# A third attention layer rewritten as one pipeline, with a diagonal product ahead of its sines, and filler products in the first attention layer

### What is the reference?

```
def qrt_damping(x):
    return jnp.sin(C1 * x) * jnp.exp(-(x * x) / PHI) + jnp.cos(C2 * x)

def ttt_filter(scores):
    int_scores = (jnp.abs(scores) * PHI_INT).astype(jnp.int32)
    mod9 = int_scores % 9
    chaos = (mod9 == 0) | (mod9 == 3) | (mod9 == 6)
    penalty = jnp.where(chaos, jnp.float32(PHI_INV), jnp.float32(1.0))
    return scores * penalty

scores = jnp.einsum('bhqd,bhkd->bhqk', q, k) / jnp.float32(math.sqrt(D_K))
scores = ttt_filter(scores)
attn = jax.nn.softmax(scores, axis=-1)
attn = attn * qrt_damping(attn)
ctx = jnp.einsum('bhqk,bhkd->bhqd', attn, v)
return ctx.transpose(0, 2, 1, 3).reshape(B, S, D_LATTICE) @ Wo + bo
```

### What was edited?

Three things change in `attn3`, one in `attn1`.

1. **Turning ahead of the sines.** The exponentials stay unnormalised in a buffer `e`. VectorE makes a diagonal matrix of the reciprocals times the turns for each of the four heads (`diagonal`, 82x328), and eight products of `e` (stationary) with this diagonal turn and normalise at once (`turn_scaled`). VectorE copies the result from banks 4 and 5 into `z` (`copy_scaled`); this takes the place of stage 7. All that follows is done on turned weights, so `turn_weights`, `copy_turned` and the buffer `aT` go.
2. **Values stationary.** `weigh` now holds 64 columns of the values stationary and streams the 82 columns of the turned weights; heads of even and odd number write the lower and upper 64 partitions of a bank, in turn. ScalarE copies a tile's sums out (`copy_out`), and `turn_out` turns them back with a doubled identity (`ident2`, 64 columns more in the parameters) and adds the bias, six tiles ahead of the last `weigh`, two behind it. `add_out` runs twice instead of eight times.
3. **One pipeline.** The stages are cut anew: stage 1 now takes scores, filter and maxima of twelve steps, stage 2 of the other four beside the sines of the first eight, stage 3 is the softmax and argument of the second eight, stage 4 their sines and output. The comparison of the filter is written so that subtracting one falls away; `thirds` works in place.
4. **Fillers.** In `attn1`, `keep_busy` issues products whose result nobody reads: 4 of 512 columns ahead of the first scores, 12 behind them, and one of 240 columns in every four heads.

```diff
+def keep_busy(pe, w, out, n, start=True):
+    rows, cols = out.shape
+    constant = w.full["narrow_rest"]
+    for _ in range(n):
+        pe.matmul(out, constant[:, 0:rows], constant[:, 128:128 + cols], start=start, stop=start)
...
+            keep_busy(pe, w, ps[4], 4)
             scores(0)
+            keep_busy(pe, w, ps[4], 12)
...
+                        if hd % 4 == 1:
+                            keep_busy(pe, w, ps[4 + 2 * t + hd // 4][:, 272:BANK], 1)
...
-            def turn_weights(j):
+            def turn_scaled(j):
                 i = j % STEPS
-                pe.wait_ge(a_ready, j + 1)
+                pe.wait_ge(diag_ready, j + 1)
                 if j:
-                    pe.wait_ge(aT_ready, j)
+                    pe.wait_ge(z_ready, j)
...
-                            last = pe.transpose(ps[4 + par][0:TP, (2 * c + t) * TP:(2 * c + t + 1) * TP],
-                                                frac[:, i, par, c, t * TP:(t + 1) * TP], w.ident[0:TP, 0:TP])
+                            last = pe.matmul(ps[4 + par][0:TP, (2 * c + t) * TP:(2 * c + t + 1) * TP],
+                                             e[:, i, par, c, t * TP:(t + 1) * TP], diag[:, j % 2, 2 * par + c, :],
+                                             start=True, stop=True)
...
+                            last = pe.matmul(ps[6 + tile % 2][par * D:(par + 1) * D, 0:TP],
+                                             vals[:, 2 * (tile // 2) + t, hd * D:(hd + 1) * D],
+                                             frac[:, j % STEPS, par, c, t * TP:(t + 1) * TP],
...
+            def turn_out(first, bank, count):
+                pe.wait_ge(oT_ready, first + count)
+                for i in range(count):
+                    o = ps[bank][0:TP, i * D:(i + 1) * D]
                     pe.matmul(o, w.ones_row[:, 0:TP], w.a3_bo[:, :], start=True, stop=False)
+                    last = pe.matmul(o, oT[:, first + i, :], w.ident2[:, :], start=False, stop=True)
+                last.then_inc(out_ps, 1)
...
+            for i in range(STEPS):
+                if i < 2:
+                    scores(ALL - 2 + i)
+                weigh(i)
+            for i in range(STEPS):
+                turn_scaled(STEPS + i)
+            for i in range(STEPS):
+                weigh(STEPS + i)
+                if i == STEPS - 2:
+                    turn_out(0, 0, EARLY)
+            turn_out(EARLY, 1, NT - EARLY)
...
+            for i in range(STEPS + 2):
+                if i < STEPS:
+                    exponentials(STEPS + i)
+                if i < 2:
+                    copy_out(2 + i)
+                if i >= 2:
+                    damping(STEPS + i - 2)
...
+            for t in range(STEPS + 4):
+                floor(t)
+                if 2 <= t < STEPS + 2:
+                    recip(t - 2)
+                keep(t)
+                if 2 <= t < STEPS + 2:
+                    diagonal(t - 2)
+                filtering(t)
+                if t >= 4:
+                    whole_turns(t - 4)
+                peaks(t)
+                if 3 <= t < STEPS + 3:
+                    copy_scaled(t - 3)
+                shift(t)
+                if t >= 4:
+                    rest(t - 4)
...
+            for i in range(STEPS + 1):
+                if i < STEPS:
+                    recip(STEPS + i)
+                if i >= 1:
+                    copy_scaled(STEPS + i - 1)
+                if i < STEPS:
+                    diagonal(STEPS + i)
+                if i >= 1:
+                    square(STEPS + i - 1)
+                    whole_turns(STEPS + i - 1)
+                    rest(STEPS + i - 1)
```

More of the change, by code:

```diff
@@ L2368, in weigh @@
-                last.then_inc(used, 1)
+                if pair == 0 and tile >= 2:
+                    pe.wait_ge(oT_ready, tile - 1)
+                pe.wait_ge(a_ready, j + 1)
+                for c in range(2):
+                    for t in range(2):
+                        for par in range(2):
+                            hd = 2 * (2 * pair + c) + par
+                            last = pe.matmul(ps[6 + tile % 2][par * D:(par + 1) * D, 0:TP],
+                                             vals[:, 2 * (tile // 2) + t, hd * D:(hd + 1) * D],
+                                             frac[:, j % STEPS, par, c, t * TP:(t + 1) * TP],
+                                             start=(pair == 0 and c == 0 and t == 0), stop=(pair == 1 and c == 1 and t == 1))
@@ L2386, in _ @@
             pe.wait_ge(k_ready, 4)
-            for t in range(STEPS):
-                scores(t)
+            scores(0)
+            for t in range(STEPS + 2):
+                if t + 1 == STEPS:
+                    pe.wait_ge(q_ready, 4 * GROUPS)
+                    pe.wait_ge(k_ready, 4 * GROUPS)
+                scores(t + 1)
                 if t < 4:
@@ L2600, in times_weight @@
                 dve.tensor_tensor(flat(frac, i), flat(damp, i), flat(z, i), ALU.mult).then_inc(a_ready, 1)
-            for t in range(STEPS + 3):
-                for s, behind in ((8, 3), (0, 0), (4, 1), (2, 0), (5, 1), (6, 2), (1, 0), (10, 3), (7, 2), (3, 0)):
-                    if 0 <= t - behind < STEPS:
-                        stage(t - behind, s)
-                    if s == 0 and t < 4:
-                        for i in range(4 + t, 4 * GROUPS, 4):
-                            queries(i)
@@ L2637, in _ @@
-            add_out(NT - 1)
-            dve.wait_ge(o_read, NT)
+            for t in range(STEPS + 4):
[14 more added lines that the diff above has]
+                    rest(t - 4)
+                if t < 4:
+                    for i in range(4 + t, 4 * GROUPS, 4):
+                        queries(i)
@@ new lines, in _ @@
+            for i in range(STEPS + 2):
+                j = STEPS + 4 + i // 2
+                more = i % 2 == 0 and j < ALL
+                if more:
+                    floor(j)
+                if i < STEPS:
+                    product(i)
+                if more:
+                    keep(j)
+                if 1 <= i <= STEPS:
+                    sum_up(i - 1)
+                if more:
+                    filtering(j)
+                if i >= 2:
+                    times_weight(i - 2)
+                if more:
+                    peaks(j)
+                    shift(j)
```

286 lines of the change are left out of this document (128 added, 158 removed).

### What does the profiler show before the change?

The page is one execution under the profiler, slowest core; times in us unless marked ns, Lnnn a source line. Parts: engine busy times, 40 slices in busy tenths (PEclk is TensorE's granted clock), DMA queues, the critical chain, the costliest instruction groups (busy, mean ns, idle before and its releaser), DMA issues. The chain is left out here.

```text
span 1455.7 us, 18108 instructions
## 1 busy us (share of the span) xinstructions
PE 942.4 (65%) x6432; PEld 631.3 (43%) x6432; DVE 891.8 (61%) x2004; ACT 528.8 (36%) x1096; POOL 169.0 (12%) x200
## 2 busy tenths in 40 slices
PE   3785786783757663638657866867546776637366
PEld 1354275552445231537433432845324543226364
DVE  6864554756555667886468544557655565777944
ACT  1632121151403158675335213023223132776722
POOL 0531001020410000000105200010124000000010
PEclk7765765985866776555668668588768578655558
DMA  6000000000000000000000000000000000000000
GB/s 194 1 1 1 0 1 1 2 2 0 1 1 1 1 0 1 1 1 1 0 5 1 1 1 0 1 1 2 2 0 1 1 1 1 0 0 1 0 1 5
DMA packets 2998, 8.52 MB, mean 6 GB/s; under 512 B 1589, under 2 KB 1589, under 8 KB 2717
## 3 DMA queue, kind: packets, MB, share of 16 engines
q1 hardware_dynamic: 2910, 7.38, 1.7%
HBM read 7.04 MB, written 0.34 MB: 5 GB/s over the span
## 5 line engine op out<-in xcount | busy, mean ns | idle before, releaser
L2349 PE MATMUL banks<-p_embed,attn_frac 82*82 82x82 f32 x256 | 41.5, 343 | 106.6 <-DVE attn_frac L2600 82.4
L448 PE MATMUL banks<-p_embed,xn 82*64 82x82 f32 x112 | 21.1, 344 | 138.0 <-DVE xn L424 138.0
L436 POOL TENSOR_TENSOR ffn_sums<-ffn_sums,neg_half 82x4 f32<-82x4 f32 x28 | 27.7, 1003 | 480.8 <-DVE ffn_sums L421 480.8
L2349 PEld LDWEIGHTS banks<-p_embed,attn_frac 82*82 82x82 f32 x256 | 34.7, 190 | 110.7 <-DVE attn_frac L2600 83.8
L2366 PE MATMUL banks<-attn_vals,attn_aT 82*82 82x64 f32 x512 | 78.8, 348 | 0.0
L2366 PEld LDWEIGHTS banks<-attn_vals,attn_aT 82*82 82x82 f32 x512 | 74.3, 261 | 4.4 <-issue 2.5
L448 PEld LDWEIGHTS banks<-p_embed,xn 82*64 82x64 f32 x112 | 12.8, 159 | 144.9 <-DVE xn L424 144.9
L1603 ACT ACTIVATE ffn_probs<-banks 82x984 f32<-82x984 f32 x40 | 37.3, 982 | 99.4 <-PE banks L1484 99.4
L528 POOL TENSOR_TENSOR mamba_drive<-mamba_spread_b,mamba_dtx 128x328 f32<-128x328 f32 x64 | 57.1, 897 | 73.7 <-ACT mamba_spread_b L659 36.6
L2454 ACT ACTIVATE attn_z<-attn_z,attn_peak 82x164 f32<-82x164 f32 x128 | 53.4, 418 | 28.8 <-DVE attn_peak L2565 28.8
L816 DVE TENSOR_TENSOR_SCAN mamba_state<-banks,mamba_drive 128x328 f32<-128x328 f32 x64 | 53.4, 834 | 15.8 <-issue 8.6
(11 more groups left out here) (430 smaller groups left out, 2533.3 us busy)
## 6 DMA issues: line engine op xcount, KB each, us to landing
p_rest<-p_rest_dram SPq DMA_DIRECT2D x1, 2442.0 KB
low<-p_low_rest_dram SPq DMA_DIRECT2D x1, 1524.5 KB
patches<-p_patches_dram SPq DMA_DIRECT2D x3, 288.0 KB, 3.9
p_pairs<-p_pairs_dram SPq DMA_DIRECT2D x1, 514.0 KB
p_scan<-p_scan_dram SPq DMA_DIRECT2D x1, 419.5 KB
p_narrow_rest<-p_narrow_rest_dram SPq DMA_DIRECT2D x1, 381.0 KB
h<-p_text_dram SPq DMA_DIRECT2D x2, 164.0 KB
out_dram<-h SPq DMA_DIRECT2D x2, 164.0 KB
```

Source lines behind the costliest of these rows:

```text
L2349: last = pe.transpose(ps[4 + par][0:TP, (2 * c + t) * TP:(2 * c + t + 1) * TP], frac[:, i, par, c, t * TP:(t + 1) * TP], w.ident[0:TP, 0:TP])
```

### How fast was the old version?

| | us |
|---|---|
| median of 3 runs | 1449.69 (1448.69 to 1453.62) |
| the profiled execution, own time | 1457.52 |
| its span, first to last instruction | 1455.7 |
| third attention layer, first scores to last output, first pass | 174.6 (518.8 to 693.4) |
| the same, second pass | 174.7 (1228.9 to 1403.6) |
| mean granted TensorE clock | 0.686 of 2.4 GHz |

### What did the forecast say?

No engine was full over the span; list order, VectorE or TensorE bound the third layer's stages, TensorE at clock 0.50 the first layer. Median 1449.7 less 38 (third) and 20 (first) gave 1392 us, range 1364 to 1428.

### Faster or slower?

Faster: a run takes 3.0% less time than it did.

| | before | changed |
|---|---|---|
| median, us | 1449.19 (4 runs, 1448.08 to 1453.62) | 1406.65 (4 runs, 1402.58 to 1410.15) |
| profiled execution, us | 1457.52 | 1410.15 |
| first attention layer, by table loads, two passes | 66.2, 65.0 | 58.1, 58.2 |
| third attention layer, first scores to last addition, both passes | 174.6, 174.7 | 157.6, 157.6 |

The change made the kernel faster: ratio 0.970, 95% interval 0.9665 to 0.9734. The forecast of 1392 was 14.7 us too low, inside its range (1364 to 1428). "By table loads" is the time from ScalarE's load of its table ahead of a layer to the load in the next; the traces have 31 such loads each, and they cut the program into the same stretches.

A forecast was written before the change was run, and what follows sets the result against it.

The forecast's parts named there:

- 29.4 + 38.4 = 67.8: Third attention layer: stage 2 at 29.4 us, filled by VectorE's work, and stage 3 at 38.4 us.
- the way to the first copy of stage 3: Last two `weigh`, exponentials and first turning before stage 3's first copy: 6.0 us, bounds 4.6 to 7.5.
- The prices of turning: Third layer: eight diagonal products, 16 records, take 2.5 us at 1.2 GHz; bounds 1.25 and 4.6.
- the step (3.87 against 4.0): Stage 3 loop: copy 0.83, diagonal 0.45, turning 2.5 and signals 0.2 follow in turn, 4.0 us a step.
- the slower rival: Third layer: turning costs 4.6 us instead of 2.5, so the total is 1470 us; chance 0.05.
- the working took 5.9 us a step: Stage 1, four steps with values: 5.9 us each, with TensorE needing 7.5 at 1.2 GHz, 3.8 at 2.4.
- Six pairs of `turn_out` 3.5: Stage 4's end: six pairs of bias and turning back, four records of 0.147 us a pair, 3.5 us.
- 26 "with hand-overs": Stage 4: VectorE's 18.3 us, then the output's products, copy and addition, 26 us in all.
- a block's pitch about 6.2, four blocks: First attention layer: clock holds at 1.00, pitch falls from 8.89 to about 6.2 us, four blocks -10.8 us.
- the forecast's 58 us: Whole kernel: 38 us saved in two calls of the third layer, 20 in two of the first.
- A clock that falls in spite of the fillers: First attention layer: TensorE's clock falls anyway and fillers cost 10 us for two calls, total 1422; chance 0.25.
- 2.4 GHz in the third layer: Third attention layer: TensorE is granted 2.4 GHz since it idles less in stages 1 and 3, total 1364; chance 0.10.

The follow-up runs named there:

- a4: The changed kernel with only the 12 fillers behind the first scores, without the 4 ahead and the small ones; ratio 0.965 to the kernel before.
- d1: The changed kernel without the bias in turning back in the third attention layer; ratio 0.963 to the kernel before, stage 4 4.8 us shorter.
- a3: The changed kernel plus eight 512-column fillers ahead of the last block's products with the values in the first attention layer; ratio 0.962 to the kernel before.
- c3: c1 plus fillers in the third attention layer, placed to delay nothing; median 1370.14 us, ratio 0.945 to the kernel before.
- b4: The changed kernel plus 512-column fillers in stages 2 to 4 of the third attention layer; ratio 0.961 to the kernel before.
- a2: The changed kernel without the small 240-column fillers inside the first attention layer's blocks; ratio 0.971 to the kernel before.
- c1: The changed kernel with first-layer fillers only in TensorE's pauses and four third-layer tiles turned back before the ninth `weigh`; ratio 0.954 to the kernel before.

### Why was the forecast near, and where it missed?

**Stages 1 to 3 of the third layer.** From the table's load behind stage 1 to VectorE's first product of stage 4 it took 67.5 us (569.25 to 636.77), forecast 29.4 + 38.4 = 67.8. In part this is luck: stage 2 took 31.5 and not 29.4, and the way to the first copy of stage 3 took 4.3 and not 6.0. The prices of turning (2.53 against 2.5), `weigh` (1.36 against 1.4), the copy (0.84) and the step (3.87 against 4.0) stood. That a diagonal product is two records and a transpose one was read rightly from the earlier trace rows; with 2.53 us against the transposes' 1.15 the slower rival is out.

The Trainium skill ("TensorE: Matmul & The Clock Gate", Terms) gives transpose mode in float32 a factor of 4. The traces here give 2.2, 2.53 against 1.15, both at 1.2 GHz.

In stage 1 the working took 5.9 us a step between both clock levels. Where TensorE had 2.4 GHz through these steps (a4) a step took 5.17, which is VectorE's list; the changed kernel's own profile has 5.37, and 5.99 for the one in which the clock was 0.50. The stage grew by 1.4 us, forecast 2.7, and in most of the later runs not at all (59.3).

**Stage 4** failed in one term. "Six pairs of `turn_out` 3.5" was priced with 0.147 a record, from products of the values; a pair took 0.93 and not 0.59, 2.7 us over eight tiles. d1 shows that taking turns between the bias's one row and the turning's 128 rows makes it. The sum was short besides: its terms add up to 26.7, and the working put 26 "with hand-overs". From VectorE's first product to the last addition it was 29.4, and these two make the 3.4 us of difference. With stage 1 the layer gained 17.0 us a pass, forecast 18.9.

**The first layer** gained 8.0 and 6.8, forecast 10. The step that failed is "a block's pitch about 6.2, four blocks": up to the last block it was 5.83, but the last ran at 1.2 GHz, because the fillers close one of two long pauses. I had not looked at TensorE's wait for the banks ahead of the last block, which no scores cover. a3 shows it: with that pause filled, the layer is 3.6 us shorter. The "eight small fillers" of a block are four.

**The sum.** Of the forecast's 58 us the traces have 47.4: 4.0 are missing in the third layer, 5.2 in the first, 1.4 in the rest of the network. Another 5 are no part of the change: the profile of before was 8.3 us above its median, that of after 3.5.

**The rivals.** A clock that falls in spite of the fillers came about for one block in four. 2.4 GHz in the third layer did not come by itself; c3 shows that it takes fillers, and then pays.

**What stays argued.** No run takes back the turning ahead of the sines or the new cut of the stages alone. The layer's 17 us are their joint gain, read from the stretches: 1.4 more in the first, 27.7 less in the second, and 9.4 more in the last two together.

### What carries over to other kernels?

Look for every pause of TensorE in a stretch whose clock matters, not for the first one only, and fill exactly the pauses: fillers among TensorE's own work cost time (some 3 us a pass beside a4, the four leading ones counted in), and so do fillers ahead of what others wait for (3.9 us in b4). Price a product by a row with the same neighbours, not only the same shape. When a stage becomes a ring through one buffer, its step is the sum around the ring. Taking a station out of the ring or making one faster is worth what lies between that sum and the busiest engine's list.

### What was not expected?

TensorE's clock fell in a pause of 0.9 us in one pass and held in the matching pause of the other (a2); in the changed kernel it fell in the last pause (0.86 over 1.7 us), in a4 it still read 1.00 through it and fell right behind. What decides was not found.

Stretches that no experiment touched differ from one profile to the next by 1.5 us and more, and the granted clock goes with it. Stage 1 of the third layer took 59.3 or 60.8 us. In all eight passes with 60.8 (both of the changed kernel are among them) the clock was 0.50 from 18 to 25 us behind the stage's start, where turning, scores and values come together; in the eighteen others of the changed kernel and its edits, 59.3 to 59.4, it was 1.00 for at least half of that time. The same place in the changed kernel and in a4:

```profile
526.50:533.30 6.80, 6.53 (x28) 4.21 (x29) 6.80 (x16) 3.91 (x11) 0.00 (x0) 0.50 0.00 0
522.40:529.20 6.80, 5.64 (x50) 3.90 (x52) 6.80 (x16) 6.07 (x19) 0.00 (x0) 1.00 0.01 2
```

Whole executions show it too: eleven of the kernel before, measured beside c1 to c3, go from 1444 us at a mean granted clock of 0.699 to 1459 at 0.685. Why the clock falls at another place in another execution stays open.
